# GRU message passing on 32 graphs: gate n moved to PSUM, one product reordered, two preparation steps moved to GpSimd, loops written out

## What was changed

The tanh output `n` and `(z-1)n` go to the PSUM banks `p_y` and `p_s` in place of SBUF, for all steps but the first three and the last; those banks served the transposes at the end, which now take `p_agg`. The three products into `p_hn` are issued behind those into `p_r`, with a semaphore of their own that VectorE waits for. The adjacency tile becomes `(adj == 0) - 1`, that is -1 on edges, and the factor `-S_A` is applied when the aggregate is copied out of PSUM. For the groups that are prepared inside the loop of steps (12 pairs), GpSimd makes the adjacency tile and the first fp32 state that VectorE made. The three-iteration hardware loops in each group of steps are written out.

```diff
 STRETCHES = [(False, -PREP, 0)]
-for _g in range(0, STEPS, GSTEPS):
-    STRETCHES += [(False, _g, _g + GP), (True, _g + GP, _g + GLAST), (False, _g + GLAST, _g + GSTEPS)]
-STRETCHES += [(False, STEPS, STEPS + 3)]
+STRETCHES += [(False, 0, STEPS + 3)]
...
-        p_last = [p_y, p_s, p_y, p_r]
+        p_last = [p_agg[0], p_agg[1], p_agg[0], p_r]
+        p_n = [p_y, p_s]
...
+        def n_home(k):
+            return (p_n if GP - 1 <= k < STEPS - 1 else n)[k % 2]
...
-                    wait(pe, s_t, s)
-                    products(p_hn, 2, WT, (hi, lo), True, True)
                     wait(pe, s_r, s)
                     products(p_r, 0, WT, (hi, lo), True, False)
                     wait(pe, s_agglo, s + 1)
                     products(p_r, 0, V, (ahi, alo), False, True).then_inc(s_pr, 1)
+                    wait(pe, s_t, s)
+                    products(p_hn, 2, WT, (hi, lo), True, True).then_inc(s_phn, 1)
                     aggregate(s, k)
...
-                        nc.scalar.activation(n[(k - 1) % 2][:, cols], ru[(k - 1) % 2][:, cols], ACT.Tanh,
+                        nc.scalar.activation(n_home(k - 1)[:, cols], ru[(k - 1) % 2][:, cols], ACT.Tanh,
...
-                    nc.scalar.activation(agg[w][:, 0, :], p_agg[w][:, :], ACT.Copy).then_inc(s_agghi, 1)
+                    nc.scalar.activation(agg[w][:, 0, :], p_agg[w][:, :], ACT.Copy, scale=-S_A).then_inc(s_agghi, 1)
...
-                    nc.vector.tensor_tensor(agg[w][:, 1, :], p_agg[w][:, :], agg[w][:, 0, :], ALU.subtract
-                                            ).then_inc(s_agglo, 1)
+                    nc.vector.scalar_tensor_tensor(agg[w][:, 1, :], p_agg[w][:, :], -S_A, agg[w][:, 0, :],
+                                                   ALU.mult, ALU.subtract).then_inc(s_agglo, 1)
...
-                    nc.vector.tensor_scalar(A[:, q, :, :], adj_in[w][:, :, :], 0.0, S_A,
-                                            ALU.not_equal, ALU.mult).then_inc(s_a, 1)
+                    nc.vector.tensor_scalar(A[:, q, :, :], adj_in[w][:, :, :], 0.0, 1.0,
+                                            ALU.is_equal, ALU.subtract).then_inc(s_a, 1)
...
-                nc.vector.scalar_tensor_tensor(n[w][:, cols], z[w][:, cols], 1.0, n[w][:, cols],
+                nc.vector.scalar_tensor_tensor(n_home(k - 1)[:, cols], z[w][:, cols], 1.0, n_home(k - 1)[:, cols],
                                                ALU.subtract, ALU.mult).then_inc(s_v, 1)
...
-                nc.vector.scalar_tensor_tensor(h[:, slot(o, k - 1), cols], n[w][:, cols], -S_H, zh[w][:, cols],
+                nc.vector.scalar_tensor_tensor(h[:, slot(o, k - 1), cols], n_home(k - 1)[:, cols], -S_H, zh[w][:, cols],
                                                ALU.mult, ALU.add).then_inc(s_hnew, 1)
...
                 if real(k):
+                    wait(dve, s_phn, s + 1)
                     wait(dve, s_r, s + 1)
...
-                if k >= -1:
+                if -1 <= k < GP:
                     adjacency_tile(s, k)
-                if p := prepared(s, k, 3):
-                    q, _ = p
-                    wait(dve, s_ht0, 16 * (q + 1))
-                    nc.vector.tensor_tensor(h[:, q, :], hT[:, q, 0, :], hT[:, q, 1, :], ALU.add).then_inc(s_h0, 1)
+                if k < GP:
+                    first_sum(s, k)
...
+                    if k >= GP:
+                        wait(pool, s_adj_in, 16 * (q + 1))
+                        nc.gpsimd.tensor_scalar(A[:, q, :, :], adj_in[w][:, :, :], 0.0, 1.0,
+                                                ALU.is_equal, ALU.subtract).then_inc(s_a, 1)
+                if k >= GP and (p := prepared(s, k, 3)):
+                    q, _ = p
+                    wait(pool, s_ht0, 16 * (q + 1))
+                    nc.gpsimd.tensor_tensor(h[:, q, :], hT[:, q, 0, :], hT[:, q, 1, :], ALU.add).then_inc(s_h0, 1)
```

More of the change, by code:

```diff
@@ L176, in gnn_program @@
         s_pr = sem("p_r_done")
+        s_phn = sem("p_hn_done")
         s_pz = sem("p_z_done")
@@ L679, in adjacency_tile, with first_sum @@
                     wait(dve, s_adj_in, 16 * (q + 1))
-                    nc.vector.tensor_scalar(A[:, q, :, :], adj_in[w][:, :, :], 0.0, S_A,
-                                            ALU.not_equal, ALU.mult).then_inc(s_a, 1)
+                    nc.vector.tensor_scalar(A[:, q, :, :], adj_in[w][:, :, :], 0.0, 1.0,
+                                            ALU.is_equal, ALU.subtract).then_inc(s_a, 1)
+            def first_sum(s, k):
+                if p := prepared(s, k, 3):
+                    q, _ = p
+                    wait(dve, s_ht0, 16 * (q + 1))
+                    nc.vector.tensor_tensor(h[:, q, :], hT[:, q, 0, :], hT[:, q, 1, :], ALU.add).then_inc(s_h0, 1)
             def minus_n(s, k, i, cols):
```

## The computation

```python
def gru(m, h):                       # C = D = 128
    i_r, i_z, i_n = split(m @ w_ih.T + b_ih, 3)
    h_r, h_z, h_n = split(h @ w_hh.T + b_hh, 3)
    r = sigmoid(i_r + h_r); z = sigmoid(i_z + h_z)
    n = tanh(i_n + r * h_n)
    return (1 - z) * n + z * h

A = (adj != 0)                       # adj [32, 256, 256], 0/1, about 0.8% ones
h = relu(layernorm(x))               # x [32, 256, 128] fp32
for l in range(5):
    m = h @ weight[l]
    h = gru(einsum('bij,bid->bjd', A, m), h)
out = x + h * nodemask[..., None]
```

## The kernel as it stood

| | before |
|---|---|
| time, median of 3 (us) | 446.72 (446.58 to 446.75) |
| span of the profiled execution (us) | 445.2 |
| TensorE matmuls, busy | 399.8 us (90%) |
| VectorE, busy | 375.2 us (84%) |
| ScalarE, busy | 305.1 us (69%) |
| GpSimd, busy | 266.2 us (60%) |
| chain that ended last | VectorE 45%, TensorE 17%, ScalarE 17%, issue 16% |
| granted TensorE clock | full in all slices but the last |

### One profiled run, no edit

One profiled execution on the slowest core, in us unless ns is written; L12 is line 12 of the kernel. 1 busy time (PEld: TensorE's weight loads), 2 busy tenths in 40 slices (PEclk: granted clock), 3 DMA queues, 4 the chain that ended last, 5 costly groups with the idle time before them and its releaser, 6 DMA issues.

```text
span 445.2 us, 7685 instructions
## 1 busy us (share of the span) xinstructions
PE 399.8 (90%) x2119; PEld 204.8 (46%) x2119; DVE 375.2 (84%) x658; ACT 305.1 (69%) x489; POOL 266.2 (60%) x225
## 2 busy tenths in 40 slices
PE   4779989898978998999988999998897899999994
PEld 3345444454534544444444454444443455555551
DVE  5999888888999888888899979888889977767677
ACT  4767857677756877776856685758585677777762
POOL 2555666666677556666667765656666764454442
PEclk9999999999999999999999999999999999999998
DMA  7642544434524744343434464444543433223223
GB/s 209 190 91 57 122 103 102 118 71 119 96 48 95 156 82 118 71 118 72 119 72 94 95 133 81 118 73 118 109 79 71 94 74 61 58 47 67 51 49 94
DMA packets 125124, 42.22 MB, mean 95 GB/s; under 512 B 99046, under 2 KB 125100, under 8 KB 125100
## 3 DMA queue, kind: packets, MB, share of 16 engines
q1 hardware_dynamic: 124208, 41.50, 42.9%
q10 hardware_dynamic: 892, 0.43, 0.4%
HBM read 13.34 MB, written 4.19 MB: 39 GB/s over the span
## 4 chain that ended last, share of the span: by engine, by line
DVE 45%; PE 17%; ACT 17%; issue 16%; DVEq 2%; DMA 1%; ACTq 1%; POOL 0%; SPq 0%; POOLq 0%
DVE n L687 10%; ACT n L524 9%; DVE h L695 8%; DVE ru L706 6%; DVE ru L750 5%; ACT z L554 4%; DVE A L680 4%; PE p_agg L413 3%; DVE adj_in L628 3%; DVE h L759 3%; ACT h L512 3%; DVE adj_in L636 2%; PE p_z L445 2%; PE p_z L444 2%; PE p_r L444 2%
## 5 line engine op out<-in xcount | busy, mean ns | idle before, releaser
L797 POOL TENSOR_TENSOR hT<-h,hT 128x512 f16<-128x512 f32 x77 | 89.1, 1158 | 107.3 <-ACT hT L550 107.3
L804 POOL TENSOR_TENSOR zh<-z,h 128x512 f32<-128x512 f32 x80 | 116.4, 1455 | 4.4 <-ACT z L554 4.4
L687 DVE SCALAR_TENSOR_TENSOR n<-z,n 128x512 f32<-128x512 f32 (+1 forms) x81 | 71.1, 877 | 51.6 <-ACT n L524 51.6
L524 ACT ACTIVATE n<-ru,bias,scales 128x512 f32<-128x512 f32 (+1 forms) x81 | 65.0, 804 | 65.2 <-DVE ru L706 65.2
L413 PE MATMUL p_agg<-A,hN 128*128 128x256 f16 x640 | 83.0, 273 | 0.9 <-POOL hN L777 0.8
L550 ACT ACTIVATE hT<-h 128x512 f16<-128x512 f32 x77 | 48.4, 628 | 43.1 <-DVE h L695 43.1
L413 PEld LDWEIGHTS p_agg<-A,hN 128*128 128x128 f16 x640 | 62.5, 98 | 25.6 <-POOL hN L777 1.3
L537 ACT ACTIVATE ru<-p_r,bias_r,scales 128x512 f32<-128x512 f32 x80 | 61.5, 769 | 10.9 <-PE p_r L445 10.6
L695 DVE SCALAR_TENSOR_TENSOR h<-n,zh 128x512 f32<-128x512 f32 (+1 forms) x81 | 66.7, 823 | 1.9
L554 ACT ACTIVATE z<-p_z,bias_z,scales 128x512 f32<-128x512 f32 x80 | 61.3, 766 | 3.6 <-PE p_z L445 3.6
L706 DVE TENSOR_TENSOR ru<-ru,p_in 128x512 f32<-128x512 f32 (+1 forms) x81 | 54.2, 671 | 7.3 <-PE p_in L445 7.0
(11 more groups left out here) (117 smaller groups left out, 713.5 us busy)
## 6 DMA issues: line engine op xcount, KB each, us to landing
adj_in<-in_adj SPq DMA_DIRECT2D x16, 512.0 KB, 3.9
out<-adj_in SPq DMA_DIRECT2D x15, 256.0 KB, 2.5
xs<-in_x SPq DMA_DIRECT2D x14, 256.0 KB, 3.9
hN<-hT SPq DMA_TRANSPOSE x77, 3.1
xs<-in_x SPq DMA_DIRECT2D x1, 512.0 KB, 3.9
h<-in_L_gnn_weight SPq DMA_DIRECT2D x1, 320.0 KB, 5.3
hT<-hN SPq DMA_TRANSPOSE x16, 3.0
out<-h SPq DMA_DIRECT2D x2, 128.0 KB, 1.8
```

The source lines that it names most:

```text
L524: nc.scalar.activation(n[(k - 1) % 2][:, cols], ru[(k - 1) % 2][:, cols], ACT.Tanh, bias=bias[:, 2:3], scale=scales[:, 2:3]).then_inc(s_n, 1)
L687: nc.vector.scalar_tensor_tensor(n[w][:, cols], z[w][:, cols], 1.0, n[w][:, cols], ALU.subtract, ALU.mult).then_inc(s_v, 1)
L797: nc.gpsimd.tensor_tensor(hT[:, pair, 1, :], h[:, pair, :], hT[:, pair, 0, :], ALU.subtract).then_inc(s_lo, 1)
L804: nc.gpsimd.tensor_tensor(zh[k % 2][:, :], z[k % 2][:, :], h[:, slot(s, k), :], ALU.mult).then_inc(s_zh, 1)
```

## On the chip

Faster: a run takes 2.9% less time than it did.

The kernel took 433.78 us (median of 4, 432.94 to 435.9) against 446.74 us before on the same chip: ratio 0.9714, 95% interval 0.9689 to 0.9739, 13.0 us less. Inside the stretch where groups are prepared the steps became shorter, though less than forecast.

What follows compares the result with a forecast made beforehand. VectorE and each step's tail were taken to hold TensorE back, at most about 39 us; an average of 5.0 us over 63.9 steps gave 446.7 - 24.7 = 422.0 us, 8 times in 10 between 412 and 435.

Steps and rivals of the forecast that it cites:

- TensorE idle behind VectorE, at most 39 us to gain: 63.9 steps between 16 and 360 us: 5.38 us each could fall to TensorE's own 4.77, at most about 39 us back.
- the steps that send out a result: In these steps VectorE keeps about 5 us of work, one reason not all 39 us were expected.
- The wait for p_hn should go by the new order: First bank of a step: TensorE's 24.2 us wait in 300 us nearly all goes with p_hn behind p_r.
- n in PSUM takes 250 ns off (z-1)n and 100 off the new state: VectorE's two gate operations each step: 250 ns less for (z-1)n, from 934 ns, and about 100 less for the new state.
- 34 us of preparation leave VectorE: Adjacency tile (1263 ns) and first state (1606 ns) of 12 pairs leave VectorE, 34 us in all.
- An average step of 5.0 us, with GpSimd's load inside it and no amount of its own: The 63.9 steps average 5.0 us, giving 24 to 25 us; GpSimd nearly full in steps where it makes the tile.
- the slower case: GpSimd needs 5 us or more per tile, z*h and new state come late, ending near 452 us; slower given 0.05.
- The loops give a few tenths at each of 12 bodies: Three-iteration hardware loops written out: a few tenths of a us each at 12 bodies.

## Afterwards

### Why the prediction was right in direction and range, and wrong in its sum

**The main cause.** The change is the balance of three parts. n and (z-1)n in PSUM: alone in the kernel before it gave 20.0 us (447.0 to 427.0). The first fp32 state of coming pairs on GpSimd: 10.1 us (426.3 to 416.2). The adjacency tile on GpSimd: it took back 17.6 us (416.2 to 433.8). The product order and the written-out loops gave nothing: undone singly beside a VectorE tile they left 415.7 us each. With n in PSUM and both preparation parts on VectorE, order and loops together were worth 0.7 us (427.0 to 426.3), within the spread of the runs. The steps -20.0 - 0.7 - 10.1 + 17.6 lead from 447.0 to 433.8 us one kernel after another, so that they add up to the measured gain shows nothing by itself. Nor are the parts independent: with n in SBUF, the first state on GpSimd, the new order and the written-out loops together gave only 3.0 us (446.99 to 443.95), and n in PSUM behind them another 27.7 (443.95 to 416.21).

**TensorE idle behind VectorE, at most 39 us to gain: right as far as tried.** Steps took 5.38 us before and 4.76 to 4.77 us once nothing was prepared. With the tile alone back on VectorE the kernel took 416.2 us, so 30.8 us of the 39 can be had; no kernel went beyond. The prediction also expected the steps that send out a result to stay long. With the tile back, the four such steps between one group and the next took 6.0 us (VectorE also makes a tile in it), 4.7, 4.7 and 4.7 to 5.5 us, against 5.9, 6.3, 5.7 and 5.7 in the kernel before.

**The wait for p_hn should go by the new order: wrong as a source of time.** The wait was real, 24.2 us in 300 us, but it was TensorE seeing a late VectorE at whichever bank came first. With n in PSUM, both preparation parts on VectorE and the new order, TensorE waited 10.3 us in 300 us for the aggregate's lo part; with the old order (and the hardware loops) 11.1 us for p_hn; the two kernels took 426.3 and 427.0 us. With VectorE on time, p_hn first took 415.7 us and waited 3.1 us. Reordering moved the wait and not the time.

**n in PSUM takes 250 ns off (z-1)n and 100 off the new state: the sizes were right, the reason was not given.** They fell from 934 to 694 ns and from 826 to 690. The prediction took the 676 ns of an operation with an operand in PSUM as what (z-1)n would cost there, without saying why the two differ. But with all operands in SBUF the same operation takes 690 ns whenever GpSimd is idle. The mean of 934 was made of such operations and of others, up to 1.7 us, that began while GpSimd worked: 38 of 79 in the kernel before, each ending 0.54 to 0.55 us after GpSimd's z*h. Thirteen new states stood in the same way behind GpSimd's lo part of a coming pair's state. Together these 51 operations were 27 us longer than 0.69 us each. With n in SBUF and z*h cut to 8 of 512 columns, (z-1)n took 696 ns in SBUF, and the kernel 419.7 us in place of 443.9 us. PSUM makes nothing faster here; it frees VectorE from waiting for GpSimd. The Trainium skill, "SBUF — State Buffer", section "Who interferes with whom", says that a VectorE instruction with two SBUF inputs contends with a GpSimd instruction that reads SBUF, and one with at most one SBUF input (outside the 2-port perf modes) does not. By that rule both gate operations leave the conflict when n leaves SBUF, and the traces agree: 411 to 1739 ns with n in SBUF (the lowest is a half-size one), 678 to 697 ns in PSUM. What n in PSUM is worth depends on what else GpSimd does: undone beside a VectorE tile, with the first state on GpSimd, it cost 27.7 us, and not 20.0. Of the 79 (z-1)n in that kernel 60 were held, 12 of them behind the first state that GpSimd now makes, against 38 in the kernel before. How much of the 7.7 us comes from this, and how much from the new timing of the steps, was not measured.

**34 us of preparation leave VectorE: right for one half, outweighed for the other.** The first state gave 10.1 us for 12 pairs: it fell in a step where VectorE had no gap. VectorE lost 52 us of busy time in all, where some 60 were expected, and GpSimd gained 39 in place of 50. The 34 us were slightly too high, since the 1606 ns of the first state stood for three of the ten in 300 us, and the other seven took less:

```profile
L759 DVE TENSOR_TENSOR h<-hT x7 | 8.9, 1265 | 0.0
```

The tile, 1.3 to 1.5 us, had little to give: with it on VectorE three of the four steps with a tile took 5.04 us, 0.28 above TensorE's own 4.76 us.

**An average step of 5.0 us, with GpSimd's load inside it and no amount of its own: this is the term that was mis-sized.** The average measured 5.16 us in the same stretch. The text said that GpSimd would be nearly full in the step with the tile, and left some 14 of the 39 us for this and for the steps that send a result together; a z*h that comes late stood only in the slower case, with a tile of 5 us. The mechanism of that case set in already at 3.65 us, since the tile stands in front of the lo part and z*h. The new state then waited up to 2.4 us, the aggregate's lo part behind it held TensorE, and the step took 6.57 us in place of 5.04. This alone cost 17.6 us. Without it the kernel gained 30.5 us, more than the 24.7 forecast, with 4.90 us a step in that stretch: the other parts together were taken too low. The two errors are of opposite sign, and that 433.8 us lies inside 412 to 435, by 1.2 us, is in part luck. The Trainium skill, "GPSIMD Engine Reference", section 4.1 "Engine selection", calls one-input elementwise work on GpSimd roughly line-rate. The measurement differs: 3647 ns for 1024 columns of compare and subtract against 1519 ns for the same operation put back on VectorE (1264 ns with n in SBUF), and the measurement decides.

**The loops give a few tenths at each of 12 bodies: wrong.** With the loops kept, beside a VectorE tile, the kernel took 415.66 us against 416.21. The steps of the last group, which ran inside a loop at 4.76 us before the change, had already shown it.

### What to carry to other kernels

When an instruction of fixed size shows a mean well above its median, look at what runs beside it before pricing a faster operand. An operation of VectorE with both inputs in SBUF was 0.69 us alone and up to 1.7 us beside GpSimd, and moving one input to a spare PSUM bank was worth 20.0 us, twice what the next best part gave. Before work is given to an engine that is 60% busy, place it in that engine's order in the step where it falls, and ask what stands behind it: 12 operations of 3.65 us in front of z*h cost 17.6 us, though GpSimd was only 71% busy over the span. Whether the same tile would be free if it stood behind z*h was not tried. A wait on the first buffer of a step names the late engine, and moving the buffer back in the order does not make that engine earlier.

### What the hardware showed beyond that

Three things were not expected. A blocked VectorE instruction is shown as busy and not as waiting, so the conflict appears in no list of waits: before the change VectorE was "84% busy", and some 27 of its 375 busy us were time in which (z-1)n or the new state stood behind GpSimd. GpSimd's compare-and-subtract with one fp32 input cost 3647/1024 = 3.6 ns a column, more than its two-input subtraction at 1182/512 = 2.3 ns. And the conflict had a second side: GpSimd's sum of result and x took 1649 ns in the mean before and 1270 ns after. Where n lives decides it: with n moved to PSUM in the kernel before and nothing else changed it took 1270 ns, and with n in SBUF it took 1650 ns, even when z*h was cut to 8 columns (1651 ns). In the three kernels with n in SBUF each of the 13 began 0.15 to 0.17 us after a new state had begun on VectorE, so here it is GpSimd that is held.
